# Two portions of the Gram work moved apart, and five fields instead of four or five picked by matmul

**Profiler page.** The page is one execution under the profiler, slowest core; times in us unless marked ns, Lnnn a source line. Parts: engine busy times, 40 slices in busy tenths (PEclk is TensorE's granted clock), DMA queues, the critical chain, the costliest instruction groups (busy, mean ns, idle before and its releaser), DMA issues.

```text
span 593.4 us, 29555 instructions
## 1 busy us (share of the span) xinstructions
PE 534.9 (90%) x13240; PEld 488.4 (82%) x13240; DVE 305.2 (51%) x1031; ACT 265.8 (45%) x633; POOL 427.6 (72%) x451
## 2 busy tenths in 40 slices
PE   2777889999899999999899999998999999997977
PEld 1766778889798988989798998988888997996876
DVE  2988526555464536545284554644455563633350
ACT  2765425354453624445161544543354552532651
POOL 6777777777777777777777777777777777777700
PEclk9989899999999999999999999999999999998999
DMA  6776343443444344443433434343444434347300
GB/s 176 241 258 192 109 124 109 113 117 108 122 113 122 109 113 116 112 123 109 123 107 112 120 112 122 108 123 106 114 121 113 120 107 121 109 115 248 107 26 1
DMA packets 31170, 72.96 MB, mean 123 GB/s; under 512 B 10674, under 2 KB 15300, under 8 KB 30788
## 3 DMA queue, kind: packets, MB, share of 16 engines
q0 software_dynamic: 21312, 58.22, 34.3%
q1 hardware_dynamic: 9444, 12.61, 7.2%
q10 hardware_dynamic: 288, 0.23, 0.1%
HBM read 70.16 MB, written 0.01 MB: 118 GB/s over the span
## 4 chain that ended last, share of the span: by engine, by line
PE 81%; POOL 9%; issue 7%; ACT 1%; DMA 1%; DVE 0%; ACTq 0%; POOLq 0%
PE pick_ps L390 28%; PE gram_ps L373 19%; PE tr_ps L352 16%; PE mlp_ps L405 10%; POOL emb L338 9%; PE mlp_ps L424 5%; PE mlp_ps L416 3%; PE mlp_ps L431 2%; ACT wide L272 1%; DMA emb<-tables,rows 1%; ACT h L571 0%; DMA base<-table_base 0%; ACT h L577 0%; ACT xt L247 0%; DVE y L502 0%
## 5 line engine op out<-in xcount | busy, mean ns | idle before, releaser
L338 POOL DMA_INDIRECT emb<-tables,rows x444 | 426.8, 961 | 136.8 <-issue 129.9
L390 PE MATMUL pick_ps<-hot,parts 128*128 128x128 bf16 x3264 | 199.3, 221 | 2.3 <-issue 2.1
L247 DVE COPY xt<-tr_ps 128x512 f32<-128x512 f32 (+1 forms) x128 | 80.8, 646 | 232.5 <-PE tr_ps L352 210.8
L390 PEld LDWEIGHTS pick_ps<-hot,parts 128*128 128x128 bf16 x3264 | 189.5, 99 | 6.9 <-issue 3.8
L352 PE MATMUL tr_ps<-ident,emb 128*128 128x128 f32 x888 | 137.9, 282 | 35.3 <-issue 18.6
L373 PE MATMUL gram_ps<-xt 128*32 128x32 f32 x8192 | 129.1, 200 | 14.8 <-issue 10.7
L373 PEld LDWEIGHTS gram_ps<-xt 128*32 128x32 f32 x8192 | 102.0, 110 | 47.8 <-issue 42.3
L352 PEld LDWEIGHTS tr_ps<-ident,emb 128*128 128x128 f32 x888 | 99.9, 144 | 41.0 <-issue 37.1
L247 ACT COPY xt<-tr_ps 128x512 f32<-128x512 f32 (+1 forms) x128 | 75.6, 608 | 115.4 <-PE tr_ps L352 107.5
L558 ACT COPY xt<-pick_ps 128x256 f32<-128x256 f32 x68 | 42.1, 619 | 158.1 <-PE pick_ps L390 138.3
L484 DVE TENSOR_SCALAR hot<-want,row_of 128x128 bf16<-128x128 uint16 x544 | 96.8, 278 | 12.7 <-PE pick_ps L390 12.5
(11 more groups left out here) (21 smaller groups left out, 110.7 us busy)
## 6 DMA issues: line engine op xcount, KB each, us to landing
emb<-tables,rows POOLq DMA_INDIRECT x444
stage<-picked SPq DMA_DIRECT2D x10, 512.0 KB
want<-picked_ids SPq DMA_DIRECT2D x15, 160.0 KB, 3.5
parts<-w_last SPq DMA_DIRECT2D x1, 2048.0 KB, 9.8
w_sb<-w SPq DMA_DIRECT2D x1, 1024.0 KB, 8.0
w_sb<-w SPq DMA_DIRECT2D x1, 512.0 KB, 8.2
out<-y SPq DMA_DIRECT2D x16, 0.5 KB
dots<-low SPq DMA_DIRECT2D x14, 7.5 KB
```

Source lines behind the costliest of these rows:

```text
L247: return copy(here.rearrange("p h s (a f) -> p a h s f", f=nf), src)
L338: nc.gpsimd.indirect_dma_start(out=emb[:, g % RING, :], out_offset=None, in_=tables, in_offset=bass.IndirectOffsetOnAxis(ap=rows[:, g:g + ...
L390: last = nc.tensor.matmul(pick_ps[:, h, :], parts[:, i, f, v, h * P:(h + 1) * P], hot[:, n % 2, v, :], start=(v == 0 and i == 0), stop=(v ...
```

**Old kernel.**

- time, median of 3 runs: 592.83 us
- time of the profiled execution: 595.18 us
- its span: 593.4 us
- TensorE busy with matmuls: 534.9 us (90%), 13240 matmuls
- of it picks (L390): 199.3 us, 3264 matmuls
- of it transposes (L352): 137.9 us, 888 matmuls
- of it Gram matrices (L373): 129.1 us, 8192 matmuls
- of it first layer, tiles 0 to 13 (L405): 60.6 us, 448 matmuls
- of it second layer (L424): 31.4 us, 256 matmuls
- GpSimd busy, 444 gathers: 427.6 us (72%)
- VectorE and ScalarE busy: 305.2 us (51%) and 265.8 us (45%)
- chain of work that ended last: TensorE 81%, GpSimd 9%, issue 7%

**Computes.**

```python
e = jnp.stack([tbl_f[ids[:, f]] for f in range(32)], axis=1)   # 2048 x 32 x 256
dots = jnp.einsum('bnd,bmd->bnm', e, e)
z = dots[:, iu, ju]                                            # the 496 pairs i < j
h = jnp.concatenate([z, dense_ctx], axis=1)                    # 2048 x 512
h = jnp.maximum(h @ W_top1 + b_top1, 0.0)
h = jnp.maximum(h @ W_top2 + b_top2, 0.0)
y = h @ W_top3                                                 # 2048 x 1
```

**Patch.** Every tile but the first now picks five fields, so that it has 27 gathers, and there are 437 in all. The two shares of a Gram step came at three and four pairs after the step's last transpose, one right after the other; they now come at two and four pairs. The picks move to pairs 6, 8, 9, 11 and 12 of a tile, the first layer to pairs 0 and 2, and the second to pair 4. The loops over pairs are rewritten in turns, but with `together = 0` each turn holds one pair.

```diff
--- before.py
+++ after.py
@@ -25,7 +25,7 @@
 FG = 4
 PAIR = 2
 PARTS = 3
-PICKED = [0] + 7 * [5, 4] + [5]
+PICKED = [0] + 15 * [5]
 
 
 def spans(picked):
@@ -42,17 +42,17 @@
 RING = 20
 TR_SLOTS = 4
 
-LAG = 3
 SHARES = [range(0, 4), range(4, 8)]
+LAGS = [2, 4]
 UNITS = [(0, 1), (2, 3)]
 LAST_UNITS = [(0, 1), (2,), (3,)]
 LAST_LAG = 2
 HOT_LEAD = 3
 SPLIT_AT = [0, 3, 6, 9, 12]
 FIRST_PICK_AT = [3, 6, 9, 12, 15]
-PICK_AT = {4: [4, 6, 9, 11], 5: [4, 6, 8, 10, 12]}
-LAYER1_AT = {0: [0], 1: [1], 2: [2, 3]}
-LAYER2_AT = 5
+PICK_AT = {4: [6, 8, 9, 11], 5: [6, 8, 9, 11, 12]}
+LAYER1_AT = {0: [0, 1], 2: [2, 3]}
+LAYER2_AT = 4
 LAYER3_AT = 7
 PLAIN_LAYER1_AT = [9, 10, 11, 12]
 
@@ -108,6 +108,16 @@
         return max(first_gather(t) + n for n, (s0, _, ns, _) in enumerate(SPANS[t])
                    if s0 < (s + 1) * SS and s0 + ns > s * SS) // PAIR
 
+    def turns():
+
+        together = 0
+        return [(2 * m, 2 * m + 1) for m in range(together)] + [(q,) for q in range(2 * together, NQ)]
+
+    def place_of(q):
+
+        t = max(t for t in range(NT) if first_pair(t) <= q)
+        return t, q - first_pair(t)
+
     def plain(t):
 
         return t >= NT - 2
@@ -124,11 +134,10 @@
     def shares_due(q):
 
         due = []
-        for t in {tile_of(gathers_of(min(p, NQ - 1))[0]) for p in (q - LAG - 2, q) if p >= 0}:
+        for t in sorted({tile_of(gathers_of(min(p, NQ - 1))[0]) for p in (q - LAGS[-1], q) if p >= 0}):
             for s in range(STEPS):
-                at = last_pair(t, s) + (LAG if t < LAST else LAST_LAG)
-                for k, groups in enumerate(SHARES):
-                    if min(at + (k if t < LAST else 0), NQ) == q:
+                for lag, groups in zip(LAGS, SHARES):
+                    if min(last_pair(t, s) + (lag if t < LAST else LAST_LAG), NQ) == q:
                         due.append((t, s, groups))
         return due
 
@@ -433,9 +442,11 @@
                 last.then_inc(layer3_done, 1)
 
             pe.wait_ge(ident_ready, 1)
-            for t in range(NT):
-                for i, q in enumerate(pairs_of(t)):
+            for turn in turns():
+                for q in turn:
                     transpose_pair(q)
+                for q in turn:
+                    t, i = place_of(q)
                     for due in shares_due(q):
                         multiply(*due)
                     for u, f in picks_due(t, i):
```

**Predicted.** The prediction took GpSimd to set the pace in the steady part, with TensorE just fitting: 592.8 - 8.8 (seven fewer gathers) + 2.5 (long Gram shares) = 586.5 us, range 580 to 597 us.

**Effect.** The kernel now needs 0.8% more time.

The kernel became slower: 596.75 us, median of 15 runs (592.27 to 599.22), against 591.62 us (590.02 to 594.22) for the kernel before, measured beside it. The ratio is 1.008, with a 95% interval of 1.0062 to 1.0099. The two profiled executions do not stand in the middle of these: that of after, with 592.69 us, is the second fastest of its 15 runs, and that of before, with 595.18 us, is slower than all of its 15. So the two pages differ by -2.5 us in span, the other way round from the medians. What follows reads from them where time moved to; the size of the loss comes from the medians alone.

The account below looks back on a forecast made before the run.

Parts of the forecast that it names:

- GpSimd's side: Gathers on GpSimd: 7 fewer at 1.25 us each free 8.8 us, leaving 33.8 us for a tile's 27 gathers.
- TensorE's sum for a tile: TensorE's unstretched work in a tile: transposes 7.2, Gram shares 5.6, picks 13.5, MLP 6.3 us; 32.6 us fits into 33.8 us.
- Gram term: Gram shares on TensorE: 8 in a tile at 0.70 us, 5.6 us; 2 to 3 us taken back for long ones.
- The other terms: TensorE's remaining work in a tile: transposes 7.2 us, 5 picks at 2.69 us for 13.5 us, MLP about 6.3 us.
- The prediction's reason: Gram shares on TensorE: most now stand between a pick or layer and another, so fewer long ones were expected, though not none.
- The way to the other side: TensorE's instruction count stretches shares to near 1.1 us: 35.8 us a tile, about 612 us or less; slower by over 0.5%: 0.16.
- the expected gain: Whole kernel: 8.8 us freed on GpSimd, with 2.5 us taken back for long Gram shares, from 592.8 to 586.5 us.
- start and tail stay as they are: Outside the steady part of the kernel: no change in time was expected at its start or its tail.

Follow-up runs that it names:

- the two kernels with room on TensorE: Both against the whole change: lowest bf16 part left out of every pick, 32 matmuls instead of 48, 585.33 us; each pick as 24 matmuls of 256 columns, 584.93 us.

**Why the prediction was wrong.**

The main cause of the outcome: TensorE, not GpSimd, sets the pace of the changed kernel. Seven more picks cost it about 19 us (210.7 against 191.6 us, from the start of each stretch to the start of the next), and a tile takes it 34.57 us where GpSimd's 27 gathers take 33.8 us. With only the number of picks changed, and everything in its old place, the kernel took 603.43 us against 592.39 us; with the matmuls of each pick cut from 48 to 32 the whole change took 585.33 us. This shows why the gain of 8.8 us did not come. That an ordinary execution is some 5 us slower than before is shown by the medians alone: the profiled execution of the kernel after, at 592.69 us, is one of the fastest, and what makes the others some 4 us longer is not shown.

**GpSimd's side was right.** The prediction said that seven gathers less free 7 x 1.25 = 8.8 us, so that the kernel takes 584.0 us if nothing else stands in the way. With the new places and the old 444 gathers GpSimd issued its last gather at 561.1 us, with the whole change at 552.3 us, 8.7 us earlier, and the two kernels with room on TensorE took 585.33 and 584.93 us.

**The step that failed is TensorE's sum for a tile**, in its Gram term. The prediction counted 8 Gram shares (16 samples each) at the unstretched 0.70 us, 5.6 us, and so 32.6 us in all, which fits into 33.8 us; the stretching was put in once, as 2 to 3 us for the whole kernel. Measured in tiles 2 to 14, a share has a mean of 0.99 us, which makes 8 x 0.99 = 7.9 us, or 2.3 us more in every tile and some 30 us in these 13 tiles. The other terms nearly cancel: picks 13.8 us instead of 13.5 us, transposes with their waits 6.9 us instead of 7.2 us, MLP 6.0 us instead of 6.3 us. Together that is 34.6 us. The margin of 1.2 us in 33.8 us was to be checked with the mean of the shares, and that mean could be read before: 1.15 us. With 1.15 us the prediction's own sum is 36.2 us, over GpSimd's 33.8 us; the prediction used such a mean, near 1.1 us, only for the case that it held less likely.

**That the new places shorten the shares came out in direction, but was not the way to 0.70 us.** Their mean was 1.15 us before and 1.02 us after the whole change. It is not steady, though: with the new places and the old number of picks it was 1.05 us, and with the new places and shorter picks 1.15 us, one profiled execution each. The prediction's reason was that most shares would have a pick or a layer ahead of them instead of another share. That does not describe the change: of the 120 shares of tiles 0 to 14, 64 come behind a pick or a layer (with the transposes of one pair between) after the change, and 74 before it; 49 now come behind two pairs of transposes. And the trace of before speaks against the reason: past 85 us, the 27 shares that followed another share in this way had a mean of 1.02 us, and the 33 that followed a pick 1.28 us. The places still gave back some 6 us of the 11.0 us that the picks alone cost, above all in the shares: 143.3 us from stretch to stretch with the picks alone, 130.4 us with both.

**The way to the other side was named, with the wrong reason.** It let the number of TensorE instructions stretch the shares, and made 35.8 us for a tile and 612 us of it. The direction came true, at 596.75 us. The number of instructions is not what does most of it: with 24 matmuls in a pick instead of 48, for the same columns, the mean share went from 1.02 to 0.97 us only. That 596.75 us lies just inside the stated range of 580 to 597 us speaks for nothing: the forecast was a gain of 6 us, on GpSimd's pace, and the kernel lost 5 us on TensorE's.

**Where the expected gain went:** into the ring of gather buffers. TensorE came 9.1 us behind the issue of a gather in tile 2 and 19.3 us in tile 15, against 4.6 and 5.8 us before. The ring holds 25 us of gathers, so GpSimd showed no wait for it and seemed to be as full as before. With the picks added and the places left as they were, the lag reached 22 us, and GpSimd waited 8.3 us for buffers. The prediction's "start and tail stay as they are" failed with it: the last transposes came 17.0 us after the last issue, against 7 us before.

**What to carry to other kernels.**

When two engines are both nearly full, work moved from one to the other pays only up to the smaller margin; take the margin of the receiving engine from the mean duration of its pieces, pauses included, and multiply by the pieces in a tile before you call it enough. A ring between the two hides which one is late: read the lag from issue to use, tile by tile, and not only the waits of the producer. Test the bound by making the receiver's work shorter, even if that leaves out part of the computation: here it turned 596.75 us into 585.33 us and showed which engine was the bound.

**What the runs showed of the hardware.**

The pauses of TensorE within dense Gram shares were not expected. Past the start of the kernel, at 85 us, matmuls of one share began more than 60 ns after the one before them 109 times, for 28.9 us in all, in the profile after, and 135 times, for 36.2 us, in that of before; a whole share without one takes 0.70 us for 64 matmuls. They wait for nothing that the profile shows.

Most of them show no tie to the loading of instructions: the profile after has 107 packets of 16 KB in the queue of instructions, about one in each 256 of TensorE's 27,554 records, lasting 0.88 to 1.61 us, and the pauses are spread over all the time between two of them (2.9 us of pauses ended within 0.5 us of the start of a load, 6.0 us between 2.5 and 3 us after one, 5.2 us between 4 and 5 us). The longest ones are another matter. With TensorE's records counted in blocks of 256 from the first, all 13 pauses over 0.7 us that the six profiles show past 85 us lie at record 192 or 193 of a block. In the profile after these two positions hold 5.1 us of the 28.9 us, where an even spread would put 0.2 us, and most of that falls near the end, where three of them follow each other 255 and 256 records apart (timeline of TensorE):

```profile
549.29 0.25 PE L382 MATMUL gram_ps<-xt 128*32 128x32 f32 x3 [1.50 <-issue]
...
554.56 0.47 PE L382 MATMUL gram_ps<-xt 128*32 128x32 f32 x34 [0.83 <-issue]
...
558.76 0.65 PE L382 MATMUL gram_ps<-xt 128*32 128x32 f32 x52 [1.03 <-issue]
```

That is 3.4 us of idle time on an engine that is late there anyway, so by estimate the last transposes would come 13.6 us behind the last gather without it, and not 17.0 us; in the profile before no share pauses for more than 0.7 us near the end. One such place in each block points to the loading of instructions, but no run here takes it away.

The Trainium skill, on the page "Runtime: NRT & Kernel Launch", section "Instruction fetch mechanics", says that an engine's instructions are refilled in 16 KiB blocks of 256 and that this is mostly hidden. The count of packets agrees with the first; with the second, 5.1 us in a span of 590.9 us agree, if the pauses at these two positions are what a block costs. What causes the other pauses stays open.
